# A decoder layer on one core: second tiles behind both attentions, the experts one group later

## The chip, the cores and the metric

The kernel runs on one core of a Trainium2 chip. The metric is the time of one execution on the device, in microseconds, and the median over several executions. TensorE (PE) multiplies and transposes, VectorE (DVE), ScalarE (ACT) and GpSimd (POOL) work elementwise, and SyncE (SP) issues every DMA of this kernel. PSUM, where TensorE writes, has 8 banks.

## The reference

One decoder layer on `x` of 64 sequences x 64 tokens x 128 features, in float32, with pre-normalisation:

```
x = x + self_attention(layernorm(x))       # 16 heads of 64, causal, Wq Wk Wv and proj
x = x + cross_attention(layernorm(x), ctx) # 16 heads of 8, keys and values from ctx
x = x + experts(layernorm(x))
# experts: scores = sigmoid(x gate_w'), 4 groups of 4, the best 2 groups, the best 4 experts in them,
#   weights normalised * 2.5; y = sum_e w_e * (silu(x w1_e') * (x w3_e')) w2_e', 16 experts of 96,
#   plus one shared expert of 96 without a weight
```

All 16 experts are computed for every token, and the weight of an expert that was not chosen is zero.

## The kernel before

The 4096 tokens are 16 groups of 256 (two tiles of 128 tokens, `NPAIR` = 2). A group passes through three parts. Part a is self attention: `a_ln`, `a_norm` (the norm), `a_xT` (transposes), `a_qk` (queries and keys, 8 pairs of heads), `a_v`, `a_s` (scores and softmax), `a_t` (probabilities transposed), `a_pv`, `a_zt` (copy), `a_pr` (projection, gives `X1`). Part b is cross attention: `b_ln`, `b_norm`, `b_xT`, `b_qk`, `b_kbd` (keys laid out in blocks), `b_s`, `b_t`, `b_v`, `b_pv`, `b_write` and `b_back` (a round through DRAM that reorders the result), `b_zt`, `b_o` (gives `X2`). Part c is the experts: `c_ln`, `c_norm`, `c_xT` (transposes to `x3T`, `x3_hi`, `x3_lo`), `c_lg` (logits), `c_route` (nine short links on VectorE that find the experts and their weights), `c_ct` (weights transposed to `combT`), `c_cb` (weights written to DRAM and read back spread over all partitions to `CB`), `c_gu` (13 chunks of 128 columns of both first products, TensorE, then ScalarE, VectorE twice and GpSimd, with three buffers `HB`), `c_dn` (13 chunks of the second product, all into one bank), `c_out` (adds `X2b`, a copy of `X2`, and gives `yo`, which goes out by DMA).

The order is written out by hand for each engine in `ORDERS` (L55). Each engine walks its list once per iteration; a word such as `c_gu.4-3` means chunk 4 of the group that is 3 behind. There are 16 + `LAG` iterations (`run`, L278), and a step whose group doesn't exist in an iteration is left out. So before there are 19 iterations, of which the first three have no full experts and the last three no self attention. `BANKS` (L87) gives every step its PSUM bank. An engine takes its steps strictly in the order of its list: a step that waits holds all behind it. The waits for a bank are counted by `before` and `wait_banks` (L255, L266) from the two tables.

The tiles that matter: `X1` is written by `a_pr` (L875) and read by `b_ln`, `b_norm` and, on GpSimd, by `b_xT` (L1116), which gives `X1b` = `X1` + bias. `X2` is written by `b_o` (L911), read by `c_ln`, which also copies it to `X2b` (L927), and by `c_norm`. `x3T`, `x3_hi`, `x3_lo` are written by `c_xT` (ScalarE L730, VectorE L934) and read by `c_lg` and all `c_gu`: ScalarE's `c_xT` waits till the group before has made its last `c_gu`.

Once, in the first iterations, the weights are split in a high and a low part. For `w13` (the experts' first products) VectorE does it at L1074, ahead of its first `c_ln` (L1078). TensorE starts with 14 products of the unit matrix (L634).

Of the kernel before, what the change touches and what calls it, by code (L numbers as in the profile page):

```python
# [12 lines left out]
P = 128  # L13
E = 128
# [52 lines left out]
        b_v.0-2 b_t.2-2 c_ct.0-3 c_gu.0-3 b_s.3-2 c_gu.1-3 a_xT.0 b_t.3-2 c_gu.2-3 c_gu.3-3 a_qk.0 c_gu.4-3  # L67
        a_qk.1 a_qk.2 a_qk.3 a_qk.4 c_gu.5-3 a_qk.5 a_qk.6 c_gu.6-3 a_qk.7 c_gu.7-3 c_gu.8-3 b_xT.0-1
        c_gu.9-3 a_s.0 c_gu.10-3 a_s.1 c_gu.11-3 b_qk.0-1 a_t.0 b_zt.0-2 c_gu.12-3 a_s.2 b_zt.1-2 a_t.1
        a_v.0 a_s.3 a_v.1 a_v.2 a_v.3 b_s.0-1 a_zt.0 a_t.2 c_xT.0-2 a_t.3 c_lg.0-2 a_zt.1 b_s.1-1 b_s.2-1  # L70
        b_t.0-1 a_zt.2 a_zt.3 b_t.1-1""",
    "vector": """
# [1160 lines left out]
```

## Time and profile before

| | |
|---|---|
| median of three executions | 842.65 us (839.99 to 845.27) |
| profiled execution, its own time | 838.66 us |
| span of its instructions | 836.6 us |
| mean granted TensorE clock | 0.968 |
| TensorE busy | 761.6 us, 91% |
| weight loads busy | 679.8 us, 81% |
| VectorE busy | 616.9 us, 74% |
| ScalarE busy | 444.5 us, 53% |
| GpSimd busy | 298.0 us, 36% |

A busy share is that of the whole span. The granted clock is given in shares of 2.4 GHz; it has two levels, 1.2 and 2.4. Busy times of TensorE overlap a little from one product to the next, as each is pipelined. The bracket at the end of a timeline row is the idle time of the engine just ahead and what ended it. An iteration's start is told here by its `a_xT` (L395), which is at 9.0, 45.6, 75.9, 119.5 us for the first four groups and at 688.9 for the last.

### The profile page before, as it was taken

To read this page: it belongs to the slowest core of one execution; us is meant where nothing else is said; L and a number is where in the kernel's file an instruction comes from. 1 tells how busy PE (TensorE), PEld (TensorE's weight loads), DVE (VectorE), ACT (ScalarE), POOL (GpSimd) and SP (SyncE) were. 2 spreads that over 40 slices of the span, in tenths; PEclk is the share of its full clock that TensorE was granted. 3 is DMA by queue.
4 is the path that set the end of the run, shared out by engine and by line. 5 is a ranking of instruction groups with operands and counts; after the bars stand their busy time and mean duration, and the time that the engine had idled before them with its cause. 6 is when DMAs were issued, how large, how long until landed. Compare 5 with 4: busy or idle time off the path is not lost.

```text
span 836.6 us, 27305 instructions
## 1 busy us (share of the span) xinstructions
PE 761.6 (91%) x10916; PEld 679.8 (81%) x10948; DVE 616.9 (74%) x1752; ACT 444.5 (53%) x1080; POOL 298.0 (36%) x413
## 2 busy tenths in 40 slices
PE   6679699999999999999999999999999999987846
PEld 5568489798988889898988988798888989786746
DVE  4545777969597886969787886969687796968454
ACT  5466546656455655647455655647454565624211
POOL 1212315334352514334351514334352523432304
PEclk9799999999999999999999999999999999998887
DMA  9200112131311213031311213030311213030302
GB/s 251 68 21 7 29 33 60 32 86 28 81 36 52 42 50 68 28 90 28 65 43 56 47 45 74 27 91 27 69 41 56 46 35 83 21 84 15 89 23 68
DMA packets 124525, 45.88 MB, mean 55 GB/s; under 512 B 75248, under 2 KB 123504, under 8 KB 124272
## 3 DMA queue, kind: packets, MB, share of 16 engines
q1 hardware_dynamic: 124400, 44.14, 21.6%
q8 instruction: 87, 1.43, 0.7%
q14 instruction: 38, 0.31, 0.1%
HBM read 39.65 MB, written 4.46 MB: 53 GB/s over the span
## 4 chain that ended last, share of the span: by engine, by line
PE 51%; DVE 23%; DMA 8%; SPq 6%; issue 5%; ACT 2%; POOL 2%; POOLq 0%; DVEq 0%; ACTq 0%
PE PS L576 11%; PE PS L387 6%; PE PS L389 6%; PE PS L388 6%; SPq L350 5%; DMA CB<-comb_dram 4%; PE PS L434 4%; DVE mxB L849 3%; DMA comb_dram<-combT 3%; PE PS L467 3%; DVE DB L853 3%; PE PS L505 2%; PE PS L443 2%; PE PS L485 2%; PE PS L414 2%
## 5 line engine op out<-in xcount | busy, mean ns | idle before, releaser
L1107 POOL TENSOR_TENSOR HB<-HB,CB 128x256 f32<-128x256 f32 x192 | 137.8, 734 | 264.3 <-DMA CB<-comb_dram 153.7
L758 ACT ACTIVATE HB<-PS 128x256 f32<-128x256 f32 (+1 forms) x208 | 80.0, 386 | 158.6 <-PE PS L576 113.6
L1008 DVE SCALAR_TENSOR_TENSOR HB<-HB,PS 128x256 f32<-128x256 f32 (+1 forms) x208 | 86.1, 414 | 87.9 <-ACT HB L758 86.4
L387 PE MATMUL PS<-x_hi,w_hi 128*128 128x256 f32 (+1 forms) x416 | 127.7, 307 | 18.2 <-ACT PTB L722 10.1
L576 PE MATMUL PS<-w2s,HB 128*128 128x128 f32 (+1 forms) x832 | 131.4, 292 | 13.8 <-POOL HB L1107 13.6
L576 PEld LDWEIGHTS PS<-w2s,HB 128*128 128x128 f32 (+1 forms) x832 | 112.5, 201 | 20.1 <-POOL HB L1107 19.7
L388 PE MATMUL PS<-x_hi,w_lo 128*128 128x256 f32 (+1 forms) x416 | 117.8, 283 | 0.0
L389 PE MATMUL PS<-x_lo,w_hi 128*128 128x256 f32 (+1 forms) x416 | 117.6, 283 | 0.0
L1088 POOL TENSOR_TENSOR rs<-ve,half 128x2 f32<-128x2 f32 x48 | 33.4, 695 | 196.4 <-DVE ve L823 195.0
L387 PEld LDWEIGHTS PS<-x_hi,w_hi 128*128 128x128 f32 (+1 forms) x416 | 79.6, 191 | 25.4 <-ACT PTB L722 13.7
L1010 DVE SCALAR_TENSOR_TENSOR HB<-PS,HB 128x256 f32<-128x256 f32 (+1 forms) x208 | 88.2, 424 | 7.2
L1127 POOL TENSOR_TENSOR DA<-DA,rA 128x512 f32<-128x512 f32 x64 | 66.6, 1045 | 58.1 <-DVE rA L872 58.1
L388 PEld LDWEIGHTS PS<-x_hi,w_lo 128*128 128x128 f32 (+1 forms) x416 | 79.8, 192 | 0.1
L389 PEld LDWEIGHTS PS<-x_lo,w_hi 128*128 128x128 f32 (+1 forms) x416 | 79.5, 191 | 0.0
L387 PE MATMUL PS<-xT_hi,wqk_hi 128*128 128x256 f32 x256 | 76.0, 297 | 2.8 <-ACT xT_hi L647 1.5
L654 ACT ACTIVATE KT<-PS,bqk 128x256 f32<-128x256 f32 x128 | 63.1, 493 | 19.6 <-PE PS L389 18.9
L388 PE MATMUL PS<-xT_hi,wqk_lo 128*128 128x256 f32 x256 | 73.0, 285 | 0.0
L389 PE MATMUL PS<-xT_lo,wqk_hi 128*128 128x256 f32 x256 | 72.8, 284 | 0.0
L655 ACT ACTIVATE QT<-PS,bqk 128x256 f32<-128x256 f32 x128 | 63.3, 495 | 0.0
L467 PE MATMUL PS<-wproj,zT 64*128 64x128 f32 x1024 | 61.5, 275 | 1.4 <-issue 1.2
L467 PEld LDWEIGHTS PS<-wproj,zT 64*128 64x128 f32 x1024 | 58.4, 188 | 3.4 <-issue 1.3
L849 DVE TENSOR_REDUCE mxA<-PS 128x8 f32<-128x512 f32 x64 | 43.6, 682 | 16.9 <-PE PS L434 16.9
(137 smaller groups left out, 1658.5 us busy)
## 6 DMA issues: line engine op xcount, KB each, us to landing
CB<-comb_dram SPq DMA_DIRECT2D x128, 96.0 KB, 2.6
CB<-comb_dram SPq DMA_DIRECT2D x128, 64.0 KB, 2.5
CB<-comb_dram SPq DMA_DIRECT2D x128, 32.0 KB, 2.4
xin<-in_x SPq DMA_DIRECT2D x16, 128.0 KB, 2.7
cin<-in_ctx SPq DMA_DIRECT2D x16, 128.0 KB, 2.6
xres<-in_x_hba SPq DMA_DIRECT2D x32, 64.0 KB
z_dram<-zc SPq DMA_DIRECT2D x32, 64.0 KB, 4.2
zr<-z_dram SPq DMA_DIRECT2D x32, 64.0 KB, 2.6
```

Of the source, the lines that this page charges most:

```text
L387: mm(o, w_hi, x_hi, start=True, stop=False)
L388: mm(o, w_lo, x_hi, start=False, stop=False)
L389: return mm(o, w_hi, x_lo, start=False, stop=True)
L467: last = mm(bank_of("a_pr", t)[:, 0:E], zT[d, r, :], wproj[d, r, :], start=(r == 0), stop=(r == NR - 1))
L576: last = mm(bank_of("c_dn", 0)[:, t * E:(t + 1) * E], HB[c % 3][0:m, t * P:(t + 1) * P], w2s[0:m, c, :], start=(c == 0 and t == 0), stop=( ...
L655: func(QT[:, j, :], b[:, 0:TG], ACT.Identity, bias=bqk[:, 0, j:j + 1])\
L758: func(HB[c % 3][0:m, :], bank_of("c_gu", c)[0:m, 0:TG], ACT.Tanh, scale=0.5)\
L849: red(mx[u % 2][:], S[:].rearrange("p (h k) -> p h k", k=SEQ), AX_X, ALU.max).then_inc(s_mx, 1)
L1008: stt(hb, hb, 1.0, o[0:m, 0:TG], ALU.add, ALU.mult).then_inc(dve_p1, 1)
L1010: stt(hb, o[0:m, TG:2 * TG], 0.5, hb, ALU.mult, ALU.mult).then_inc(free("c_gu", c), 1)
L1107: nc.gpsimd.tensor_tensor(HB[c % 3][:], HB[c % 3][:], CB[:, c, :], ALU.mult)\
L1127: nc.gpsimd.tensor_tensor(D, D, rA[:, u, :].unsqueeze(2).to_broadcast([P, HU, SEQ]), ALU.mult)\
```

## The change

There are now two tiles `X1` (by group modulo 2) and three tiles `X2` (modulo 3), and two sets of `x3T`, `x3_hi`, `x3_lo`. With them the waits for readers of `X1` and of the `x3` rows look one group further back, `X2b` and its copy with its semaphore are gone (`c_out` adds `X2` itself), and `b_o` waits that the group three before has left. The experts (`c_ct`, `c_cb`, `c_gu`, `c_dn`, `c_out`) are one group further behind, as are `c_ln`, `c_norm`, `c_xT`, `c_lg` and most of `c_route`; `LAG` is 4, so there are 20 iterations. The order of every engine and the table of banks are new. The warm-up has 6 products instead of 14.

```diff
 ORDERS = {
     "sync": """
-        a_s.0-1 a_ln.0 c_cb.0-3 c_cb.1-3 c_cb.2-3 c_cb.3-3 b_write.0-2 b_write.1-2 c_cb.4-3 b_back.0-2
-        b_back.1-2 c_out.0-3 b_ln.0""",
+        a_ln.0 c_cb.0-4 c_cb.1-4 c_cb.2-4 b_write.0-2 c_cb.3-4 c_cb.4-4 b_back.0-2 b_ln.0 a_s.0 b_write.1-2
+        b_back.1-2 c_out.0-4""",
     "tensor": """
-        c_ct.0-3 a_pr.0-1 a_xT.0 b_t.3-2 c_gu.4-3 c_gu.5-3 a_qk.0 b_pv.0-2 c_dn.0-3 c_dn.1-3 c_dn.2-3 a_qk.1
-        a_qk.2 a_qk.3 a_qk.4 a_qk.5 c_gu.6-3 a_qk.6 c_dn.3-3 a_qk.7 c_gu.7-3 c_dn.4-3 a_s.0 b_xT.0-1
-        c_dn.5-3 c_gu.8-3 c_gu.9-3 c_dn.6-3 c_dn.7-3 c_gu.10-3 c_gu.11-3 c_dn.8-3 a_s.1 b_qk.0-1 a_t.0
-        c_gu.12-3 b_zt.0-2 a_t.1 c_dn.9-3 b_o.0-2 b_zt.1-2 c_dn.10-3 a_v.0 b_o.1-2 c_dn.11-3 c_dn.12-3 a_v.1
-        a_v.2 b_s.0-1 a_v.3 a_pv.0 a_t.2 a_t.3 c_xT.0-2 b_t.0-1 c_lg.0-2 b_v.0-1 a_pv.1 b_t.1-1 c_gu.0-2
-        c_gu.1-2 c_gu.2-2 b_t.2-1 c_gu.3-2""",
+        c_gu.1-4 b_o.0-3 b_zt.1-3 c_ct.0-4 a_pv.1-1 b_o.1-3 b_t.2-2 b_t.3-2 c_gu.2-4 a_xT.0 a_pr.0-1
+        b_pv.0-2 c_xT.0-3 a_qk.0 a_qk.1 a_qk.2 a_qk.3 c_lg.0-3 c_gu.3-4 c_gu.4-4 a_qk.4 c_gu.5-4 a_qk.5
+        c_dn.0-4 c_dn.1-4 c_dn.2-4 c_gu.6-4 a_qk.6 c_gu.7-4 a_qk.7 c_dn.3-4 b_xT.0-1 c_dn.4-4 a_s.0 c_dn.5-4
+        a_v.0 c_gu.8-4 a_v.1 c_gu.9-4 c_gu.10-4 b_qk.0-1 c_dn.6-4 a_s.1 a_t.0 c_dn.7-4 a_t.1 b_v.0-1
+        c_dn.8-4 c_gu.11-4 c_gu.12-4 b_zt.0-2 c_dn.9-4 a_pv.0 b_s.0-1 c_dn.10-4 c_dn.11-4 a_v.2 a_v.3
+        c_dn.12-4 a_t.2 b_t.0-1 c_gu.0-3 a_t.3 b_t.1-1""",
...
     "vector": """
-        c_route.2-3 c_route.3-3 c_xT.0-3 c_route.4-3 c_route.5-3 c_route.6-3 c_route.7-3 c_route.8-3 a_ln.0
-        b_s.3-2 c_gu.0-3 a_norm.0 c_gu.1-3 a_pr.0-1 a_pr.1-1 a_xT.0 c_gu.2-3 b_pv.0-2 c_gu.3-3 c_gu.4-3
-        b_ln.0-1 c_gu.5-3 b_norm.0-1 c_gu.6-3 c_gu.7-3 a_s.0 a_s.1 c_gu.8-3 c_gu.9-3 a_t.0 a_t.1 c_gu.10-3
-        c_gu.11-3 a_s.2 a_s.3 c_gu.12-3 a_t.2 b_o.0-2 b_o.1-2 c_out.0-3 c_ln.0-2 a_t.3 b_s.0-1 c_norm.0-2
-        b_s.1-1 b_s.2-1 c_route.0-2 c_route.1-2""",
+        b_s.2-2 c_route.8-4 b_s.3-2 a_ln.0 b_o.0-3 b_o.1-3 a_norm.0 c_ln.0-3 c_gu.0-4 a_xT.0 c_norm.0-3
+        c_gu.1-4 a_pr.0-1 c_gu.2-4 a_pr.1-1 b_ln.0-1 b_pv.0-2 c_xT.0-3 c_route.0-3 c_route.1-3 c_route.2-3
+        c_route.3-3 c_route.4-3 b_norm.0-1 c_gu.3-4 c_gu.4-4 c_gu.5-4 c_route.5-3 c_gu.6-4 c_gu.7-4 a_s.0
+        a_s.1 a_t.0 c_gu.8-4 a_t.1 c_route.6-3 c_gu.9-4 a_s.2 a_s.3 c_gu.10-4 c_gu.11-4 a_t.2 c_gu.12-4
+        a_t.3 b_s.0-1 b_s.1-1 c_out.0-4 c_route.7-3""",
...
 }
-LAG = 3
+LAG = 4
 BANKS = {
-    "a_pr": "13", "b_pv": "5", "c_ct": "7", "c_dn": "4", "a_pv": "3602", "a_t": "1004", "a_v": "3641",
-    "a_xT": "5", "a_qk": "27627067", "a_s": "0327", "b_zt": "62", "b_o": "12", "b_t": "3467",
-    "b_v": "7", "b_xT": "2", "b_qk": "3", "b_s": "0725", "c_gu": "0246031657605", "c_xT": "1",
-    "c_lg": "0",
+    "a_pr": "43", "b_pv": "0", "c_ct": "2", "c_dn": "4", "a_pv": "5234", "a_t": "2164", "a_v": "5265",
+    "a_xT": "2", "a_qk": "26471061", "a_s": "1006", "b_zt": "16", "b_o": "16", "b_t": "1201",
+    "b_v": "3", "b_xT": "6", "b_qk": "7", "b_s": "1730", "c_gu": "5766352731506", "c_xT": "5",
+    "c_lg": "3",
 }
...
-        xh1, X1 = sb("xh1", [P, NPAIR, E]), sb("X1", [P, NPAIR, E])
+        xh1, X1 = sb("xh1", [P, NPAIR, E]), [sb(f"X1_{k}", [P, NPAIR, E]) for k in range(2)]
...
+        X2 = [sb(f"X2_{k}", [P, NPAIR, E]) for k in range(3)]
...
+        x3T = [sb(f"x3T{k}", [P, TG]) for k in range(2)]
+        x3_hi, x3_lo = ([sb(f"{n}{k}", [P, TG], F32R) for k in range(2)] for n in ("x3_hi", "x3_lo"))
...
-            for _ in range(14):
+            for _ in range(6):
                 mm(bank_of("a_xT", 0)[:, 0:P], ident[:], ident[:], start=True, stop=True)
...
             def c_xT(n, g):
                 act.wait_ge(pe_cxT, g + 1)
-                if due(g):
-                    act.wait_ge(pe_lg, g)
-                    act.wait_ge(pe_gu, NC * g)
+                if due(g - 1):
+                    act.wait_ge(pe_lg, g - 1)
+                    act.wait_ge(pe_gu, NC * (g - 1))
...
                 if p == 0:
                     dve.wait_ge(pool_xres, g + 1)
-                    if due(g):
-                        dve.wait_ge(pool_x1b, g)
-                    if due(g):
-                        dve.wait_ge(ln_xh[1], g)
+                    if due(g - 1):
+                        dve.wait_ge(pool_x1b, g - 1)
+                        dve.wait_ge(ln_xh[1], g - 1)
...
                 if p == 0:
                     dve.wait_ge(pool_x1b, g + 1)
-                    if due(g):
-                        dve.wait_ge(dve_x2b, g)
-                    if due(g):
-                        dve.wait_ge(ln_xh[2], g)
+                    if due(g - 2):
+                        wait_read(dve, "c_dn", 0, g - 3)
...
-                ln(2, X2, g)
-                if due(g):
-                    wait_read(dve, "c_dn", 0, g - 1)
-                nc.vector.tensor_copy(X2b[:], X2[:]).then_inc(dve_x2b, 1)
+                ln(2, X2[g % 3], g)
```

## Rows read from the trace of the kernel before

**Rows 1.** The page: span, and TensorE's busy tenths in 40 equal slices.
```profile
span 836.6 us, 27305 instructions
PE   6679699999999999999999999999999999987846
```

**Rows 2.** Windows: length, busy (x instructions) of PE, PEld, DVE, ACT, POOL; clock, DMA.
```profile
9.00:45.60 36.60, 25.66 (x411) 21.71 (x411) 17.75 (x30) 17.66 (x36) 6.55 (x10) 0.86 0.49 126
45.60:75.90 30.30, 25.81 (x471) 21.55 (x471) 17.71 (x44) 23.57 (x49) 9.21 (x12) 1.00 0.06 16
75.90:119.50 43.60, 34.79 (x576) 29.92 (x576) 31.80 (x87) 23.88 (x56) 9.92 (x13) 0.96 0.10 18
119.50:688.90 569.40, 552.47 (x8164) 494.61 (x8184) 452.44 (x1309) 325.71 (x804) 221.79 (x300) 0.99 0.22 52
405.40:452.20 46.80, 45.69 (x682) 40.81 (x682) 37.78 (x110) 27.11 (x67) 18.49 (x25) 1.00 0.22 53
...
732.50:771.60 39.10, 32.79 (x345) 29.58 (x344) 27.63 (x85) 13.05 (x34) 12.96 (x19) 0.91 0.22 52
771.60:809.20 37.60, 26.29 (x212) 24.26 (x212) 21.17 (x68) 7.42 (x21) 9.19 (x13) 0.82 0.23 54
809.20:836.60 27.40, 16.20 (x106) 15.36 (x106) 11.18 (x27) 4.92 (x14) 8.68 (x12) 0.84 0.21 63
```

**Rows 3.** Waits of TensorE's products, 119.5 to 732.5 us: total, times, longest.
```profile
PE PS L387 <- ACT PTB L722: 8.8, 13, 0.7
```

**Rows 4.** Timeline of VectorE, 791 to 818.2 us: start, length, instruction, idle before.
```profile
795.66 0.47 DVE L920 TENSOR_TENSOR X<-PS,X1b 128x128 f32<-128x128 f32 x2
796.54 0.42 DVE L1017 TENSOR_TENSOR yo<-PS,X2b 128x256 f32<-128x256 f32 x1 [0.41 <-PE PS L576]
...
807.60 0.19 DVE L995 SCALAR_TENSOR_TENSOR wsel_w<-ecnt,scr 128x32 f32<-128x32 f32 x1
...
808.45 0.19 DVE L1000 SCALAR_TENSOR_TENSOR wsel_w<-wsel_w,wsum 128x32 f32<-128x32 f32 x1
```

**Rows 5.** Timeline of all engines, 808 to 818.5 us.
```profile
809.22 0.26 ACT L751 COPY combT<-PS 32x128 f32<-32x128 f32 x1 [7.65 <-PE PS L559]
...
817.98 0.80 PE L576 MATMUL PS<-w2s,HB 128*128 128x128 f32 x2 [5.59 <-POOL HB L1107]
```

**Rows 6.** Timeline of all engines, 447.9 to 452.4 us.
```profile
447.92 0.48 DVE L815 BATCH_NORM_STATS2 st<-xin 128x6 f32<-128x128 f32 x2
448.06 0.49 PE L559 MATMUL PS<-ident,wsel_w 128*128 128x128 f32 x2
...
448.48 3.84 PE L467 MATMUL PS<-wproj,zT 64*128 64x128 f32 x64
...
448.80 0.69 DVE L849 TENSOR_REDUCE mxB<-PS 128x8 f32<-128x512 f32 x1
...
448.97 0.69 POOL L1088 TENSOR_TENSOR rs<-ve,half 128x2 f32<-128x2 f32 x1 [11.64 <-DVE ve L823]
449.52 0.69 DVE L853 TENSOR_TENSOR DB<-PS,mxB 128x512 f32<-128x512 f32 x1
...
450.91 0.60 DVE L828 TENSOR_SCALAR xh<-xin,mv,rs 128x128 f32<-128x128 f32 x2
```

**Rows 7.** Waits of TensorE's products, 9 to 119.5 us.
```profile
PE PS L443 <- POOL DA L1127: 4.3, 4, 3.0
PE PS L443 <- DVE DB L853: 4.0, 1, 4.0
```

**Rows 8.** Timeline of VectorE, 96 to 107 us.
```profile
96.80 4.26 DVE L1074 TENSOR_TENSOR w_lo<-w_in,w_hi 128x3264 fp32r<-128x3264 f32 x1
```

**Rows 9.** Windows, products with the tile `x_hi` alone: busy in one period.
```profile
405.40:452.20 46.80, 9.97 (x52) 1.00 0.22 53
```

**Rows 10.** Windows, line 443 alone (PE, PEld): four `a_t` in one period.
```profile
405.40:452.20 46.80, 2.29 (x16) 1.82 (x16) 1.00 0.22 53
```

**Rows 11.** Windows, line 457 alone (PE, PEld): two `a_pv` in one period.
```profile
405.40:452.20 46.80, 2.32 (x128) 2.05 (x128) 1.00 0.22 53
```

**Rows 12.** Timeline of all engines, 830 us to the end.
```profile
833.02 0.42 DVE L1017 TENSOR_TENSOR yo<-PS,X2b 128x256 f32<-128x256 f32 x1 [0.91 <-PE PS L576]
```

**Rows 13.** Waits of TensorE's products, 732.5 us to the end.
```profile
PE PS L545 <- DVE xh L828: 5.0, 2, 2.9
```

More of the change, by code:

```diff
@@ L62 @@
-        c_dn.5-3 c_gu.8-3 c_gu.9-3 c_dn.6-3 c_dn.7-3 c_gu.10-3 c_gu.11-3 c_dn.8-3 a_s.1 b_qk.0-1 a_t.0
-        c_gu.12-3 b_zt.0-2 a_t.1 c_dn.9-3 b_o.0-2 b_zt.1-2 c_dn.10-3 a_v.0 b_o.1-2 c_dn.11-3 c_dn.12-3 a_v.1
-        a_v.2 b_s.0-1 a_v.3 a_pv.0 a_t.2 a_t.3 c_xT.0-2 b_t.0-1 c_lg.0-2 b_v.0-1 a_pv.1 b_t.1-1 c_gu.0-2
-        c_gu.1-2 c_gu.2-2 b_t.2-1 c_gu.3-2""",
-    "scalar": """
[L67 to L71, printed above, removed]
@@ new lines @@
+        b_pv.0-2 c_xT.0-3 a_qk.0 a_qk.1 a_qk.2 a_qk.3 c_lg.0-3 c_gu.3-4 c_gu.4-4 a_qk.4 c_gu.5-4 a_qk.5
[3 more added lines that the diff above has]
+        c_dn.12-4 a_t.2 b_t.0-1 c_gu.0-3 a_t.3 b_t.1-1""",
+    "scalar": """
+        b_s.3-2 a_zt.2-1 a_zt.3-1 c_gu.0-4 b_t.2-2 a_xT.0 b_t.3-2 c_gu.1-4 c_gu.2-4 c_xT.0-3 a_qk.0 a_qk.1
+        a_qk.2 c_lg.0-3 a_qk.3 c_gu.3-4 c_gu.4-4 a_qk.4 a_qk.5 c_gu.5-4 a_qk.6 a_qk.7 c_gu.6-4 c_gu.7-4
+        b_xT.0-1 a_s.0 a_v.0 c_gu.8-4 a_s.1 b_qk.0-1 c_gu.9-4 a_v.1 c_gu.10-4 a_t.0 a_t.1 a_s.2 b_v.0-1
+        c_gu.11-4 b_zt.0-2 a_s.3 c_gu.12-4 a_zt.0 a_zt.1 a_v.2 b_s.0-1 a_v.3 b_s.1-1 a_t.2 b_t.0-1 a_t.3
+        b_t.1-1 b_s.2-1 b_zt.1-2 c_ct.0-3""",
@@ L78 @@
     "gpsimd": """
-        a_t.3-1 a_ln.0 a_s.0-1 b_xT.0-2 c_gu.0-3 c_gu.1-3 c_gu.2-3 c_gu.3-3 c_gu.4-3 b_ln.0-1 c_gu.5-3
-        c_gu.6-3 c_gu.7-3 c_gu.8-3 a_t.0 a_t.1 c_gu.9-3 c_gu.10-3 c_gu.11-3 b_kbd.0-1 b_kbd.1-1 a_t.2
-        c_ln.0-2""",
+        a_t.2-1 a_t.3-1 a_s.0-1 a_ln.0 c_ln.0-3 c_gu.0-4 c_gu.1-4 c_gu.2-4 b_ln.0-1 c_gu.3-4 c_gu.4-4
+        c_gu.5-4 c_gu.6-4 c_gu.7-4 a_t.0 c_gu.8-4 a_t.1 b_kbd.0-1 c_gu.9-4 b_kbd.1-1 c_gu.10-4 c_gu.11-4
+        b_xT.0-2""",
 }
-LAG = 3
+LAG = 4
@@ L551, in c_lg @@
                 for t in range(NPAIR):
-                    last = mm(bank_of("c_lg", 0)[:, t * NE:(t + 1) * NE], x3T[:, t * P:(t + 1) * P], gw[:],
+                    last = mm(bank_of("c_lg", 0)[:, t * NE:(t + 1) * NE], x3T[g % 2][:, t * P:(t + 1) * P], gw[:],
                               start=True, stop=True)
@@ L877, in a_pr @@
                     dve.wait_ge(pool_xres, g + 1)
-                    if due(g):
-                        dve.wait_ge(pool_x1b, g)
-                    if due(g):
-                        dve.wait_ge(ln_xh[1], g)
-                stt(X1[:, p, :], bank_of("a_pr", p)[:, 0:E], DH ** -0.5, xres[:, p, :], ALU.mult, ALU.add)\
+                    if due(g - 1):
+                        dve.wait_ge(pool_x1b, g - 1)
+                        dve.wait_ge(ln_xh[1], g - 1)
+                stt(X1[g % 2][:, p, :], bank_of("a_pr", p)[:, 0:E], DH ** -0.5, xres[:, p, :], ALU.mult, ALU.add)\
                     .then_inc(free("a_pr", p), 1)
@@ L886, in b_ln @@
                 wait_read(dve, "a_pr", NPAIR - 1, g)
-                ln(1, X1, g)
+                ln(1, X1[g % 2], g)
             def b_norm(n, g):
@@ L891, in b_norm @@
                     dve.wait_ge(pe_bxT, g)
-                norm(1, X1, xh2, g)
+                norm(1, X1[g % 2], xh2, g)
             def b_s(u, g):
@@ L931, in c_norm @@
                     dve.wait_ge(pe_cxT, g)
-                norm(2, X2, xh3, g)
+                norm(2, X2[g % 3], xh3, g)
             def c_xT(n, g):
                 dve.wait_ge(act_cxT, 2 * (g + 1))
-                tt(x3_lo[:], bank_of("c_xT", 0)[:, 0:TG], x3_hi[:].bitcast(F32), ALU.subtract)\
+                tt(x3_lo[g % 2][:], bank_of("c_xT", 0)[:, 0:TG], x3_hi[g % 2][:].bitcast(F32), ALU.subtract)\
                     .then_inc(free("c_xT", 0), 1)
@@ L1017, in c_out @@
                 tt(yo[:].rearrange("p t e -> p (t e)"), bank_of("c_dn", 0)[:, 0:TG],
-                   X2b[:].rearrange("p t e -> p (t e)"), ALU.add).then_inc(free("c_dn", 0), 1)
+                   X2[g % 3][:].rearrange("p t e -> p (t e)"), ALU.add).then_inc(free("c_dn", 0), 1)
             does = {"a_ln": a_ln, "a_norm": a_norm, "a_xT": a_xT, "a_s": a_s,
@@ L1120, in b_xT @@
                     wait_read(pool, "b_o", 1, g - 1)
[L1121 removed]
+                nc.gpsimd.tensor_tensor(X1b[:], X1[g % 2][:], bias_b[:], ALU.add).then_inc(pool_x1b, 1)
             def a_t(u, g):
```

16 lines of the change are left out of this document (6 added, 10 removed).

## The prediction

> **What bounds the kernel now.** I read the page's slices first [rows 1]: TensorE is busy nine tenths or more from the sixth slice to the thirty-fifth, and less at both ends. The windows [rows 2] say how much. The steady stretch from the fourth `a_xT` (119.5 us) to the sixteenth (688.9) is 12 periods of 47.45 us. The typical one lasts 46.8, with TensorE busy for 45.7 at a clock of 1.00, while VectorE is busy for 37.8, ScalarE for 27.1 and GpSimd for 18.5. So TensorE's own work bounds a period, and its waits amount to about 1.1 us. The largest is 0.7 us ahead of a `c_gu`, for a copy of `PTB` [rows 3]. Periods above 46.9 explain the rest up to 47.45; the clock is 0.99 over the stretch. The ends are another matter. Three starts take 110.5 us; the last three stretches, from one `combT` to the next and to the end, take 39.1, 37.6 and 27.4 us with 32.8, 26.3 and 16.2 of TensorE, at clocks of 0.91, 0.82 and 0.84 [rows 2].
>
> In those last stretches the timeline shows a chain [rows 4]: the last experts' `c_dn` releases `yo` at 796.54, and only then VectorE runs the norm of the next group, its transposes and its whole routing, up to `wsel_w` at 808.45. That is 12.1 us in which the experts of one group are over and the next one's can't be weighted. Then 9.3 us go until the first `c_dn` [rows 5]: weights out to DRAM and back by DMA, with TensorE idle for 5.6.
>
> **The change part by part.** The work on TensorE is the same to the instruction, except for 8 warm-up products fewer. They run before the first `a_xT` at 9.0, and what they save I put at nothing, since the first input, its norm and the weights come beside them (bounds: 0 to 2 us of the 9.0). What moves is the place of the work: the experts start one iteration later. Before, 3 iterations lacked full experts at the start and 3 lacked `a_` steps at the end, with 13 full ones between. After, it is 4, 4 and 12.
>
> Start. First iteration: 36.6 us, less 3.8 for `a_pr`, which now stands behind the next `a_xT` [rows 6], less 1.5, half of the 3.0 that `a_t.0` waits [rows 7], as two `a_v` now stand ahead of it: 31.3. Second: 30.3 as before. Third: 43.6, less four `c_gu` at 0.77 (9.97 / 13, [rows 9]), less the 4.0 wait behind the split of `w13` [rows 7, 8], less 2.0 for `c_xT`, `c_lg`, `c_ct` and part of the lost clock: 34.5. Fourth, which is new: 34.5, plus 4.3 because the split of `w13` (4.26 us on VectorE) now stands ahead of `c_ln`, `a_xT` and `c_norm` with nothing to cover it but `a_pr` [rows 6, 8], plus 1.6 for one `c_gu`, `c_xT` and `c_lg`: 40.4. With the 9.0 in front the fifth `a_xT` comes at 145.5. The fourth came at 119.5: **+26.0**. Bounds: 138 (the w13 split hidden, the lost clock not repeated) to 150.
>
> Middle. From the fifth `a_xT` to the sixteenth there are 11 periods instead of 12. Do they get shorter? The new banks take away the wait for `PTB` (`c_gu.3` no longer has the bank of a `b_t` just ahead of it), worth 0.7. In their place stands a new order in the opening of a period. Between the last `c_dn` and `a_xT` TensorE now has six groups of four transposes (0.57 each by their busy time, 2.29 / 4, [rows 10], less where they are pipelined, so 0.4), three `c_gu` (0.77), `a_pv` (1.1: 2.32 / 2, [rows 11]), `c_ct` (0.4) and small ones (0.5), some 6.7 us. VectorE in that time must run `c_out` 0.42 [rows 12], the last links of the routing 1.04 (807.60 to 808.64, [rows 4]), two softmax shifts of 1.35 (0.69 and 0.69 back to back), the norm 1.05, two `b_o` 0.5 [rows 4] and `a_norm` 0.6 [rows 6]: 6.3 us, and 0.7 of the square root on GpSimd runs beside `b_o`. The cover is 0.4 us. `a_pr` (3.8 us), which covered the norm before, no longer does. I take 0.2 us of new waits, so 0.5 saved in each period: 11 at 46.95 are 516.5 against 569.4: **-52.9**. Bounds per period: 46.2 (no wait at all) to 48.5 (the cover misses by 2). The read back of the experts' weights has more room than before: `c_dn.0` stands behind `a_pr`, `b_pv`, six `a_qk` and four `c_gu`, some 15 us, against the 9.3 that it took [rows 5]. The copy of `X2` on VectorE (L927) goes, 0.3 us, at nothing: VectorE isn't the bound. SP gets the same DMAs; `a_s.0` (`xres`) and `b_ln` (`cin`) are only moved within an iteration, each a 1 to 3 us transfer with over 10 us ahead of its reader.
>
> End. Since the last `c_dn` closes 6.7 us, and with its own tail 7.1, ahead of `a_xT`, the experts of group 11 are out 39.7 us after the sixteenth `a_xT`. From there four intervals from one `c_out` to the next remain. First: the rest of group 15's self attention, its cross attention and the experts of group 12, the same load as the stretch of 39.1 us with 32.8 busy [rows 2]; without the serial routing about 34. Second: experts of 13 beside `b_t` and `b_pv`: 26.3 busy [rows 2] plus 1.7 of waits, 28. Third: the experts alone, with the routing of group 15 run beside them. Its floor is a latency: `wsel_w` at 808.64 to `yo` at 833.02 [rows 4, 12] is 24.4, plus 0.42 and 1.04 as above, 26, and I take 27. Last: 26 and the 3.2 us after `yo` up to the end of the span, 29.3. The sum is 39.7 + 118.3 = 158.0, against 147.7 (836.6 - 688.9): **+10.3**. Bounds: 150 to 172.
>
> Sum: 26.0 - 52.9 + 10.3 = -16.6 us, on the profiled execution's own 838.66, which gives 822; its span is 836.6. The three runs have a median of 842.65, 4.0 above it, so the forecast as a median is 826.0. The same by another way: the full period that is given up (47) comes back as an iteration that needs 40 at the start, of which 26 is net, and as 10 at the end, where 24 us of serial routing (12.1 twice) go.
>
> **The clock in the tail.** The granted clock was 1.00 in the full period and 0.82 to 0.84 in the last two stretches, where TensorE waited up to 2.9 and 5.6 us between bursts [rows 2, 5, 13]. The Trainium skill (TensorE: Matmul & The Clock Gate, HAM oscillation) says that a kernel which alternates short bursts of matmuls with waits for DMA falls back to the half clock after every wait, and that the loss is the throttled time times one half. That speaks against this change, which makes more stretches of experts alone; what it would make of the time is rival C, 842 instead of 826. The trace agrees in part: the clock falls there, but to 0.82 and not to 0.5.
>
> **Rivals.** A. Both ends come out at their lower bounds and the new order has no wait: periods of 46.5 (another 5), the start at 141, the end at 154: 812 us. For it: the only waits of the steady stretch that are named have gone. Against: some transfer or bank always costs something. 0.12.
>
> B. The opening of the period waits for `a_xT`: VectorE is 1.6 us late at `c_out`, the cover of 0.4 is gone and each of 11 periods has 1.2 more: 839 us. For it: two softmax shifts stand right before `c_out`. Against: VectorE has 9 us free in a period. 0.10.
>
> C. The clock: with 0.65 instead of 0.82 in the last three intervals, 26.3 busy becomes 33.2, and likewise for the other two, together +16: 842 us. For it: the clock falls where TensorE waits [rows 2]. Against: with a wait of 5.6 us the last stretch still had 0.84. 0.08.
>
> D, the other side: VectorE is so late in the opening that everything queued behind it moves. Its place is `b_s.2`, ahead of the last link of the routing, on which `c_ct` waits, and behind `c_ct` the whole of TensorE's queue. If `b_s.0` and `b_s.1` (2.7 us) and the two `c_gu` instructions of a chunk (0.9) still have to run when the last `c_dn` ends, 3.6 us come, 3.2 beyond the cover, 35 over 11 periods: 861 us. It decides from 2.3 us per period on, where the gain of 25 us above +1% is used up. Against: 37.8 of 46.8 busy, and `b_s` stands 3 us of products ahead of the last `c_dn`. 0.06.
>
> E. The change doesn't do what it says: routing still runs behind `c_out`, so that the end costs 43.6 + 39.1 + 2 x 37.6 + 27.4 = 185 instead of 158: 853 us. Against: the new list has the links of routing between the experts' chunks, and the doubled `x3` rows free them. 0.04.
>
> **How the numbers follow.** About 1% is what a measurement of this kernel can tell from no change, here 834.2 and 851.1. The forecast of 826 has 0.60, with A faster by more than that: 0.72. B and C are within: 0.18. D and E are slower: 0.10. The bounds of the terms (start -7 to +5, middle -8 to +17, end -8 to +14) hardly all fall on one side. The range goes from 809, which takes in A, to 845, which takes in B and C, and leaves out D and E.
>
> **What will show it.** The fifth `a_xT` near 145; the span between two `a_xT` 46.5 to 47.3 in the middle; no wait of L387 for `PTB`, a short one, if any, of L395 for `xh`; the last three `yo` 28, 27 and 26 us apart and not 38; in the last stretch again a wait of about 5 us for `CB`. Wrong would be: periods at or above 48, a wait at L559 or L395 over 1 us in each, or `yo` over 33 us apart at the end.

## Result and the profile after

The changed kernel takes **798.08 us** (median of 4 runs, 796.75 to 798.98). The kernel before, timed beside it, takes 842.35 (4 runs, 839.99 to 845.27). The ratio is 0.9457 with a 95% interval of 0.9424 to 0.9490: 44.3 us or 5.4% faster. The forecast was 826.0, from 809 to 845. So the direction came as said, but the gain is nearly three times the 16.6 us forecast, and the time lies outside the range. The profiled execution took 798.5 us with a span of 796.4. One of the runs below, 850.49 us in experiment 3, was slow by a state of the chip and doesn't enter the ratio there.

The page of the changed kernel (span, busy time by engine, TensorE and its clock in 40 slices), to be held against [rows 1]:

```profile
span 796.4 us, 27206 instructions
...
PE 742.3 (93%) x10932; PEld 670.8 (84%) x10932; DVE 619.6 (78%) x1736; ACT 440.2 (55%) x1080; POOL 302.4 (38%) x413
...
PE   5788998999999999999999999999999999998876
...
PEclk9799999999999999999999999999999999999899
```

The low slices of TensorE at the right end of [rows 1], 7846, have become 8876. At the left the first seven slices are 5788998 where they were 6679699. The windows show how much each part takes. They are cut at the `a_xT` of each iteration and, from 679.90 on, at each `yo`; the columns are those of [rows 2]:

```profile
5.90:41.40 35.50, 23.75 (x348) 18.37 (x346) 18.80 (x31) 17.41 (x35) 6.49 (x10) 0.86 0.71 159
41.40:72.80 31.40, 27.38 (x482) 22.14 (x474) 17.78 (x44) 24.49 (x51) 8.52 (x11) 1.00 0.05 15
72.80:105.50 32.70, 30.24 (x544) 24.83 (x544) 18.99 (x48) 21.34 (x51) 9.16 (x12) 1.00 0.13 23
105.50:141.10 35.60, 32.79 (x570) 27.97 (x571) 30.49 (x84) 23.25 (x56) 10.21 (x13) 1.00 0.12 21
141.10:641.30 500.20, 489.68 (x7504) 451.57 (x7503) 416.80 (x1188) 295.04 (x738) 206.71 (x275) 1.00 0.23 55
322.40:367.70 45.30, 44.43 (x684) 41.06 (x683) 37.72 (x110) 26.77 (x68) 18.80 (x25) 1.00 0.23 55
...
679.90:714.40 34.50, 33.07 (x422) 30.72 (x420) 27.61 (x84) 14.97 (x40) 13.08 (x19) 0.95 0.25 59
714.40:742.40 28.00, 24.13 (x225) 20.75 (x223) 23.57 (x70) 10.19 (x26) 10.04 (x14) 1.00 0.34 73
742.40:768.50 26.10, 22.64 (x146) 20.32 (x145) 20.02 (x63) 6.09 (x18) 9.48 (x13) 0.87 0.24 67
768.50:796.40 27.90, 18.17 (x132) 16.83 (x131) 12.15 (x33) 4.92 (x14) 8.64 (x12) 0.94 0.25 68
```

| part | before | forecast | after | after less forecast |
|---|---|---|---|---|
| start, up to the fifth `a_xT` | fourth at 119.5 | 145.5 | 141.1 | -4.4 |
| middle, `a_xT` to `a_xT` | 12 x 47.45 | 11 x 46.95 = 516.5 | 11 x 45.47 = 500.2 | -16.3 |
| end, from the sixteenth `a_xT` | 147.7 | 158.0 | 155.1 | -2.9 |
| span | 836.6 | 820.0 | 796.4 | -23.6 |

Seven tenths of the miss lie in the middle. The other 4 us between 826.0 and 798.1 are the distance from the profiled execution to the median. It was 4.0 before and is -0.4 after.

The row of the typical period already holds the puzzle. Nearly the same count of products (684 and 682), at the same clock of 1.00, show 44.43 us of busy time where [rows 2] show 45.69. The forecast had taken those 45.69 for TensorE's own work.

Waits of TensorE's products in the steady stretch after, 141.1 to 641.3 us (total, times, longest), to be held against [rows 3]:

```profile
PE PS L444 <- DVE HB L1005: 9.5, 11, 0.9
PE PS L515 <- DVE X L918: 0.9, 2, 0.7
```

The wait for `PTB` is gone. A new one of 0.9 us in each period stands ahead of an `a_t`.

### The profile page after: what moved, and what is told of

It is laid out like the page before. It is cut to its first block, busy times and chain, and to the rows that moved or that the text cites. A ratio compares the mean times of both kernels' runs of the same rounds, so it can differ in the third digit from the quotient of the medians.

```text
span 796.4 us, 27206 instructions
## 1 busy us (share of the span) xinstructions
PE 742.3 (93%) x10932; PEld 670.8 (84%) x10932; DVE 619.6 (78%) x1736; ACT 440.2 (55%) x1080; POOL 302.4 (38%) x413
## 3 DMA queue, kind: packets, MB, share of 16 engines
q1 hardware_dynamic: 124400, 44.14, 23.6%
## 4 chain that ended last, share of the span: by engine, by line
PE 53%; DVE 23%; issue 7%; ACT 6%; DMA 4%; POOL 3%; SPq 3%; POOLq 0%; DVEq 0%; ACTq 0%
PE PS L468 8%; PE PS L577 6%; PE PS L388 6%; PE PS L390 6%; PE PS L389 6%; PE PS L528 4%; DVE HB L1003 3%; PE PS L458 3%; DVE mxA L850 3%; DVE smA L870 3%; DVE HB L1005 3%; PE PS L515 2%; PE PS L444 2%; DVE e_gt L985 2%; DVE e_gt L981 2%
## 5 line engine op out<-in xcount | busy, mean ns | idle before, releaser
L577 PE MATMUL PS<-w2s,HB 128*128 128x128 f32 (+1 forms) x832 | 126.7, 286 | 6.6 <-POOL HB L1101 6.0
L577 PEld LDWEIGHTS PS<-w2s,HB 128*128 128x128 f32 (+1 forms) x832 | 109.4, 194 | 20.8 <-POOL HB L1101 10.8
L1121 POOL TENSOR_TENSOR DA<-DA,rA 128x512 f32<-128x512 f32 x64 | 68.7, 1079 | 84.4 <-DVE rA L873 84.4
L668 ACT ACTIVATE DA<-DA 128x512 f32<-128x512 f32 x64 | 40.6, 635 | 43.8 <-DVE DA L854 43.8
```

What stands on the lines that cost most here:

```text
L577: last = mm(bank_of("c_dn", 0)[:, t * E:(t + 1) * E], HB[c % 3][0:m, t * P:(t + 1) * P], w2s[0:m, c, :], start=(c == 0 and t == 0), stop=( ...
L1121: nc.gpsimd.tensor_tensor(D, D, rA[:, u, :].unsqueeze(2).to_broadcast([P, HU, SEQ]), ALU.mult)\
```

## Experiments

Each median is that of the kernel named; each ratio is to the kernel before on the same chip, with its 95% interval. "Typical period" is the time from one `a_xT` to the next that most periods of the steady stretch share, 46.8 before and 45.3 after. The mean lies above it (47.45 and 45.47), since some periods are longer.

**1. The tiles alone**. The kernel before gets `X1` twice, `X2` three times and `x3T`, `x3_hi`, `x3_lo` twice. It keeps its own lists, banks, lag and warm-up.

```
-        xh2, X1b, X2 = sb("xh2", ...), sb("X1b", ...), sb("X2", ...)
+        xh2, X1b = sb("xh2", [P, NPAIR, E]), sb("X1b", [P, NPAIR, E])
+        X2 = [sb(f"X2_{k}", [P, NPAIR, E]) for k in range(3)]
...
+        x3T = [sb(f"x3T{k}", [P, TG]) for k in range(2)]
```

> The kernel before with the new tiles alone (two X1, three X2, two sets of x3 rows, no copy of X2), its own order, banks, lag of 3 and 14 warm-up products. Theory of order (the tiles only make the new order possible): no change, 838 to 844 us, period 46.8. Theory of tiles (waits for readers of X1 and of the x3 rows cost something by themselves): at least 1 us per period, 830 us or less.

Measured: 839.08 (10 runs), 0.9976 (0.9947 to 1.0005), typical period 46.8. The tiles alone bring nothing that can be measured. They only make the new order possible.

**2. The warm-up alone.** The kernel before with 6 products instead of 14 ahead of the first `a_xT`.

```
-            for _ in range(14):
+            for _ in range(6):
```

> The kernel before with 6 warm-up products instead of 14, nothing else. Theory one (the first transposes stood behind the warm-up, which runs at the low clock): the first a_xT comes at about 6.0 instead of 9.0 us and the whole kernel is 3 us shorter, 839 us. My prediction's value: nothing, 842, because the first input, its norm or the weights come next; then only a wait for the weights takes the place.

Measured: 842.86 (10 runs), 0.9999 (0.9972 to 1.0025). The first `a_xT` starts at 5.9 instead of 9.0, but the first iteration then lasts 39.4 us instead of 36.6. Two of the waits of its first 45 us, the first of which is 0.2 in the kernel before:

```profile
PE PS L387 <- ACT QT L655: 2.0, 1, 2.0
...
PE PS L387 <- DVE xT_lo L843: 1.8, 1, 1.8
```

The second of them is 1.0 before. The 3 us are given back, as the forecast's "nothing" had it.

**3. The bank alone.** The kernel before with bank 3 for the third `b_t`, so that no `c_gu` right behind it needs the bank that `PTB` is copied from.

```
-    "b_t": "3467"
+    "b_t": "3437"
```

> The kernel before with the third b_t in bank 3 instead of bank 6, so that c_gu.3 no longer waits for the copy of PTB. Theory of hidden waits (a wait of up to some 0.2 us disappears in the tail that the trace draws behind every product, so the named 0.68 us is 0.9): period shorter by 0.9 us, 12 us in all, about 830 us. Theory of named gaps: 0.68 per period, 9 us, about 833. Theory that another wait takes its place (wsel_w, on which c_ct waits right behind): under 0.3 per period, 839 or more.

Measured: 840.54 (10 runs, 835.57 to 850.49), 0.9976 (0.9947 to 1.0004), typical period 46.8. The wait of 0.7 us is gone, and the period is no shorter. Waits of TensorE's products between 172 and 690 us:

```profile
PE PS L559 <- DVE wsel_w L1000: 11.1, 11, 1.0
PE PS L387 <- ACT zT L680: 2.3, 11, 0.2
```

A wait of `c_ct` (L559) for the last link of the routing has taken its place, 1.0 us in each of 11 periods. Two chains reached the closing of the period about equally late. The row that named only `PTB` hid the other.

**4. The way of the experts' weights through DRAM.** The kernel before without the reads from DRAM that spread the weights to `CB` (the small write of `combT` to DRAM stays). `HB` is multiplied with the constant tile `bias_a`, so the experts' weights are left out of the result.

```
-                    if c % CM == 0:
-                        pool.wait_ge(s_cb[c // CM], 16 * SPREAD * (g + 1))
-                    nc.gpsimd.tensor_tensor(HB..., HB..., CB[:, c, :], ALU.mult)
+                    nc.gpsimd.tensor_tensor(HB..., HB..., bias_a[:]..., ALU.mult)
```

> The kernel before without the weights' way over DRAM: the experts' hidden rows are multiplied by a constant tile of the same shape in place of the weights, and the DMAs that spread the weights are left out (the small write to DRAM stays). Left out: 24 DMAs per group and the wait for them. Theory of hidden waits: the first three c_dn of a period, 2.1 us when paced by GpSimd, take 1.3, so the period falls by 0.5 to 0.6 us, though no row names a wait of TensorE there; each of the last three stretches gets 5 to 8 us shorter: 842 - 7 - 18 = 817 us. Theory of named gaps: the period stays at 46.8, only the tail falls: 824 us. If the lost clock of the steady stretch (four dips) comes from that paced stretch, it also goes, another 4 us.

Measured: 811.50 (4 runs), 0.9637 (0.9603 to 0.9672). The typical period falls to 46.36, by half a microsecond, and the end from 147.7 to 131.0 us. No period of the middle loses clock, and the mean falls from 47.45 to 46.38. The half microsecond can be seen in the kernel before. This is its timeline of TensorE, 454.3 to 459.6 us (start, length, instruction):

```profile
455.16 2.05 PE L527 MATMUL PS<-Vc,PTB 128*64 128x18 f32 x64
457.14 2.08 PE L576 MATMUL PS<-w2s,HB 128*128 128x128 f32 x12
458.97 0.36 PE L387 MATMUL PS<-xT_hi,wqk_hi 128*128 128x256 f32 x1
```

And that of the changed kernel, 335 to 337.5 us:

```profile
335.70 1.50 PE L577 MATMUL PS<-w2s,HB 128*128 128x128 f32 x12
336.96 0.37 PE L388 MATMUL PS<-x_hi,w_hi 128*128 128x256 f32 x1
```

The same 12 products of `c_dn.0` to `c_dn.2` start 1.83 us ahead of what follows them before, and 1.26 us after. In the kernel before they come at the pace at which GpSimd delivers `HB`, and GpSimd had waited 5.31 us for `CB`. TensorE draws this as busy time: a wait shorter than the tail drawn behind a product doesn't appear as one.

**5. Both chains at once.** The bank of experiment 3, and the routing without its tie rule: three links of 128x512 on VectorE become tiny ones.

```
-                    tt(e_eq[:], other, own, ALU.is_equal)
...
-                    link(tt(e_eq[:], e_eq[:], lower, ALU.mult))
-                    link(tt(e_gt[:], e_gt[:], e_eq[:], ALU.add))
+                    link(nc.vector.memset(gate[:], 0.0))
```

> The kernel before with the third b_t in bank 3 (no wait for the copy of PTB) and, on top, routing shorter by its rule for ties: three VectorE instructions of 0.62, 0.43 and 0.43 us in the chain from the logits to wsel_w become tiny ones. Left out: the order among exactly equal scores. Theory of the closing chain (a period of the kernel before ends by the routing of the next group, x3T to wsel_w to c_ct, a few hundredths of a us behind the wait for PTB): now both are gone, the period falls by 0.9 to 1.3 us, 12 to 16 in all, 827 to 830 us. Theory of work (TensorE is at its work, and waits only change their name): the period stays at 46.7 and the time at 840.

Measured: 825.66 (4 runs), 0.9801 (0.9747 to 0.9854), typical period 45.45. A window of a typical period:

```profile
494.20:539.70 45.50, 45.16 (x683) 40.79 (x683) 36.24 (x110) 27.09 (x67) 18.42 (x25) 1.00 0.22 55
```

The bank alone was worth 0.0 us a period. Here 1.4 go.

**6. The shorter routing alone**, with the old bank.

> The kernel before with the shorter routing alone (as in the run above, the order among exactly equal scores is left out). Theory of the closing chain: the wait for the copy of PTB still holds the period, so no more than 0.3 us per period, 838 to 842 us; in the last three stretches, where routing stands alone, 1.3 us each. Theory that VectorE's load bounds the period: 1.3 us per period, 825 us.

Measured: 836.14 (10 runs), 0.9934 (0.9909 to 0.9959), typical period 46.6. So the routing alone is worth about 0.2 a period, the bank alone 0.0 and both together 1.4. The wait for `PTB` stays, 0.7 us in each of 11 periods:

```profile
PE PS L387 <- ACT PTB L722: 7.4, 11, 0.7
```

In the end this kernel did not bring what was expected. The last `yo` stand at 758.79, 797.10 and 833.30, so 38.3 and 36.2 apart against 38.8 and 36.5 before: 0.5 and 0.3 us where 1.3 was expected of each. What holds those intervals instead was not looked for.

**7. The changed kernel, with an `a_t` in another bank.** The wait of 0.9 us at L444 stands before the second `a_t`, which takes bank 1 from a `c_gu` that VectorE has not read yet.

```
-    "a_t": "2164"
+    "a_t": "2764"
```

> The kernel after with a_t.1 in bank 7 instead of bank 1, where it waited 0.87 us in each period for VectorE's reading of c_gu.9. Theory of hidden waits: the period falls from 45.3 by 1.0 us to 44.3, 12 us in all, 786 us. Theory that another wait takes its place at once, as with the copy of PTB in the kernel before: under 0.3 us per period, 795 to 798 us.

Measured: 794.53 (4 runs), 0.9451 (0.9415 to 0.9486). A second time it gave 795.66 (6 runs), beside 797.33 for the changed kernel on the same chip, with ranges that overlap (792.7 to 797.9 and 792.9 to 799.7). The typical period is 45.15. Only 0.15 of the 0.9 us is gained: the theory of hidden waits wanted 786, and its rival, that another wait takes the place, came true. Waits from 140 to 640 us:

```profile
PE PS L388 <- DVE DA L854: 4.0, 11, 0.4
```

Again the next wait was just behind: a `c_gu` now waits 0.4 for a bank from which VectorE reads scores.

**8. Banks for three steps** (`a_t` as above, the twelfth `c_gu` to bank 1, the first `b_zt` to bank 0).

> The kernel after with a_t.1 in bank 7, c_gu.11 in bank 1 and b_zt.0 in bank 0, so that neither waits for VectorE's reading of another step right before (with a_t.1 alone moved, 0.4 us of the wait showed up at c_gu.11, which shared a bank with a_s.1). Theory (each of these waits is a matter of a bank and not of a chain): the period goes from 45.15 to 44.6, 789 us. Rival (VectorE's chain of softmax, routing and experts between a_s.1 and c_dn.9 sets this stretch): 45.1 as before, 794 us, the wait at a step behind.

Measured: 798.82 (4 runs), 0.9472 (0.9453 to 0.9491), typical period 45.2; the theory wanted 789 and its rival 794. The changed kernel itself gave 797.13 on that chip. The same wait is now 0.6 instead of 0.4:

```profile
PE PS L388 <- DVE DA L854: 6.3, 11, 0.6
```

The theory that a bank held this period falls. VectorE's queue as a whole is late there, whatever bank is waited for.

**9. One link of the routing later in VectorE's queue.** The changed kernel with `c_route.6` behind `c_gu.9` and not ahead of it.

```
-a_s.1 a_t.0 c_gu.8-4 a_t.1 c_route.6-3 c_gu.9-4 a_s.2
+a_s.1 a_t.0 c_gu.8-4 a_t.1 c_gu.9-4 c_route.6-3 a_s.2
```

> The kernel after with the seventh link of routing (three VectorE instructions, 2.3 us together, of which one takes 1.15 us beside GpSimd and took 0.43 before) behind c_gu.9 instead of ahead of it. Theory: it is this link that makes the reading of c_gu.9 late, so the wait of 0.87 us at a_t.1 goes and the time is that of the run with bank 7, 786 us. Rival: the link is in the way of a_s.2 then, and TensorE waits at a_t.2 instead, 795 us or more. If the 1.15 us is due to GpSimd's transfer of the same moment, the length of that instruction changes with its place.

Measured: 803.55 (4 runs), 0.9554 (0.9516 to 0.9591), typical period 45.5: some 6 us slower than the changed kernel. The wait at L444 is gone, but now a `c_gu` waits twice in a period, and not the `a_t.2` that the rival had named (141.1 to 641.3 us):

```profile
PE PS L388 <- DVE DA L854: 7.8, 22, 0.4
```

**10. The changed kernel without the way through DRAM.** The edit is that of experiment 4.

> The kernel after without the weights' way over DRAM, as in the same run of the kernel before: the experts' rows are multiplied by a constant tile and the DMAs that spread the weights are left out. Theory (after the change the weights have come long before the first c_dn of a full period, so the change itself bought the 0.5 us that the kernel before gained here): the period stays at 45.3 within 0.1, and only the last three stretches fall, by 2, 5 and 5 us: 785 us. Rival (the DMAs' traffic slows both kernels alike): 0.4 us per period here too, 780 us.

Measured: 792.22 (4 runs), 0.9390 (0.9366 to 0.9414), typical period 45.3, end 150.8 instead of 155.1. In the period nothing changes. The half microsecond that experiment 4 took out of the old order is not there in the new one, where `c_dn.0` stands far behind the read of `CB`. The end fell by 4 us and not by the 12 expected.

**11. `c_dn.0` to `c_dn.2` two `a_qk` later in the kernel before.** This gives them the room by order alone.

```
-a_qk.0 b_pv.0-2 c_dn.0-3 c_dn.1-3 c_dn.2-3 a_qk.1 a_qk.2
+b_pv.0-2 a_qk.0 a_qk.1 c_dn.0-3 c_dn.1-3 c_dn.2-3 a_qk.2
```

> The kernel before with TensorE's b_pv, a_qk.0, a_qk.1 ahead of the first three c_dn, instead of a_qk.0, b_pv ahead and a_qk.1 behind. So the c_dn come 0.7 us later and no longer right behind the 64 small products of b_pv. Theory of the paced stretch (c_dn waits there for weights from DRAM, partly unseen; a late arrival also lets the clock fall): half to all of 0.5 us per period and the dips of the clock in the steady stretch: 831 to 837 us. Rival (dips are chance): 838 to 842 us, with three or four dips as before.

Measured: 840.03 (8 runs), 0.9961 (0.9941 to 0.9981). The typical period is 47.07, longer by 0.25, since in most periods an `a_qk` behind them now waits for VectorE (150 to 640 us):

```profile
PE PS L387 <- DVE HB L1010: 3.1, 7, 0.6
```

The mean over the steady stretch is 47.2 against 47.45, as no period lost clock: that half of the theory came, the shorter period did not. This neither shows nor refutes the half microsecond.

**12. All three terms taken out of the kernel before**: bank, shorter routing, no way through DRAM.

> The kernel before with the third b_t in bank 3, routing without its rule for ties, and without the weights' way over DRAM (the rows are multiplied by a constant tile). Left out: the order among equal scores and the weights. Theory that the two hidden terms add up: period 46.85 - 1.4 - 0.5 = 44.95 us, so the old order without them is as short as the new one (45.3); with no dips of the clock the time is 811.5 - 17 = 795 us. Rival (they overlap, or TensorE's work in the old order is longer than in the new): 45.4 us or more, 801 us or more.

Measured: 795.05 (4 runs), 0.9462 (0.9422 to 0.9501), typical period 45.06, no period with a lost clock. Expected were 795 and 44.95. The terms add up: 1.35 (experiment 5) and 0.44 (experiment 4) make 1.79, and the period fell by 1.74. That the time is near the changed kernel's is chance: there are 12 periods of 45.1 in the middle here, where the changed kernel has 11 of 45.5, and the end lasts 128.8 us, not 155.1, without the way through DRAM. A window of a typical period:

```profile
394.80:439.90 45.10, 44.76 (x683) 40.63 (x683) 36.40 (x109) 27.18 (x67) 18.59 (x25) 1.00 0.11 20
```

**13. The changed kernel with experiment 7's bank and the shorter routing.**

> The kernel after with a_t.1 in bank 7 and routing without its rule for ties (left out: the order among equal scores), which takes 0.6, 0.6 and 1.15 us from VectorE, the last two right ahead of c_gu.9. Theory (after the bank change VectorE's chain between a_s.1 and c_dn.9 holds the period at 45.15): 44.5 us per period, 786 us. Rival (TensorE's work holds it): 45.1, 793 us.

Measured: 781.31 (4 runs), 0.9300 (0.9264 to 0.9337), typical period 44.25; expected were 786:

```profile
315.90:360.20 44.30, 44.19 (x682) 41.10 (x684) 35.98 (x109) 26.60 (x67) 18.40 (x25) 1.00 0.23 56
```

Here 2.2 us of VectorE's work (three links of 0.68, 0.60 and 1.15 that became memsets of 0.06), 1.6 of them right ahead of `c_gu.9`, took 0.9 out of the period. So it is VectorE's queue, more than a bank, that holds the changed kernel's period.

The changed kernel itself was timed twice more, beside these. It gave 797.13 (4 runs), 0.9460 (0.9435 to 0.9485), and 797.33 (6 runs), 0.9486 (0.9449 to 0.9523); both had typical periods of 45.3. Expected of these two, and of experiment 7's repeat:

> The kernel after, unchanged, timed once more on this chip beside the run with three banks. All theories: 796 to 799 us, typical period 45.3, no fallen clock between the fifth and the sixteenth a_xT.

> The kernel after, unchanged, beside the next run on the same chip. All theories: 796 to 799 us, typical period 45.3.

> The kernel after with a_t.1 in bank 7, once more. Theory (0.15 us per period, as its profile showed, and a little at the start): 794 to 796 us, 0.3% below the kernel after. Rival (the 3.5 us between them were chips and chance): 796 to 799 us.

Of all kernels that compute the whole, the changed one with experiment 7's bank had the lowest time. Its lead of 0.2 to 0.3% over the changed kernel is not settled.

## Why the prediction was right or wrong

**The step that failed** is in its first paragraph: "So TensorE's own work bounds a period, and its waits amount to about 1.1 us." From it came the term of 0.5 us saved a period, and the lower bound of 46.2 "(no wait at all)". Measured is 45.3 for the typical period and 45.47 in the mean; with one bank moved and the routing shorter in the new order it was 44.25 (experiment 13). TensorE's busy time in [rows 2] was not its own work. It fell from 45.69 to 44.43, and to 44.19 in experiment 13, for the same products. Short waits stood inside it. The wait for `PTB` shows how, in the timeline of TensorE of the kernel before, 438 to 450 us:

```profile
445.75 0.60 PE L514 MATMUL PS<-ident,DB 128*128 128x128 f32 x4
447.02 0.38 PE L387 MATMUL PS<-x_hi,w_hi 128*128 128x256 f32 x1 [0.68 <-ACT PTB L722]
```

The four products start 0.11 us apart, the last at 446.07, and each is drawn 0.27 long. From that last start to the next product it takes 0.95 us; in experiment 3, where nothing is waited for there, it takes 0.03. So the wait costs 0.92, of which the row shows 0.68. Counted from start to start, the 16 products of `b_t` take 3.12 us of a period before, 2.20 in experiments 5 and 12, and 1.50 in the new order.

What the 1.98 us per period (47.45 less 45.47) are made of, by the runs:

- The closing of the period: **1.35 us** (experiments 3, 5, 6). The forecast saw 0.7 for `PTB` and gave 0.2 back. The routing's last link was as late, and neither row nor sum had it. The new order moves both: eight of the nine links of the routing run in the iteration ahead of their experts, and the `c_gu` behind `b_t` have other banks.
- The first three `c_dn` at the pace of `CB`: **0.44** (experiments 4, 10). The prediction named the edit, "more room than before", and put it at nothing. It looked only for waits under that name and found them small.
- Single longer periods: **0.48**. The mean lay 0.65 above the typical period before and lies 0.17 above it after. Three periods with a lowered clock (below) make 0.47 of the 0.65. The prediction had them as "periods above 46.9 explain the rest". It took its 0.5 off the mean of 47.45, so it kept them whole.
- Against these, what the new order costs on balance: **0.24**, the distance from 45.06 in experiment 12 to 45.3. That it is near the forecast's 0.2 of new waits is luck. The new wait at L444 alone costs 1.0: from the start of the product before it to that of the `a_t` it takes 1.14 us, and 0.11 without a wait. A wait of a `c_gu` for the copy `zT`, named 0.2 in experiment 3 and worth 0.45 from start to start, was left in experiments 5 and 12 and is gone in the new order. The other 0.3 or so isn't traced here.

The first two were measured together as 1.74 in experiment 12, and the last is a remainder, so the sum (1.74 + 0.48 - 0.24 = 1.98) closes by construction. By the means the same is 47.45 to 46.38 for the way through DRAM, with the clock that goes with it (experiment 4), 1.07; from there to 45.11 for the closing (experiment 12), 1.27; and 0.37 back. So the largest single miss is the term that the prediction put at nothing, 1.07 a period, ahead of the closing, 1.27 where it had 0.7. Over 11 periods the forecast missed 16.3 us. The new order was not undone part by part. That it is what takes out the first term is inferred from the waits that are gone and from this sum; for the second, experiment 10 shows that nothing of it is left.

**Start.** Forecast +26.0, measured 141.1 - 119.5 = +21.6. The warm-up brought the first `a_xT` to 5.95 instead of 9.0. The iterations then lasted 35.5, 31.4, 32.7 and 35.6 against 31.3, 30.3, 34.5 and 40.4. The first is longer than forecast because it gives the warm-up back and keeps its other waits: TensorE is idle in it for 11.8 us, and was for 10.9 before, though `a_pr` has left it. This is its largest wait (5 to 141.1 us):

```profile
PE PS L614 <- DVE wsum_p L1033: 4.3, 1, 4.3
```

Before, the same wait was 3.1. "Nothing" for the warm-up was right in the sum of the first iteration. But the two terms taken off that iteration (3.8 and 1.5) did not come in full: it ends at 41.4, where the forecast had 9.0 + 31.3 = 40.3. The fourth iteration was the larger miss, 4.8 us. The prediction had "nothing to cover it but `a_pr`" for the split of `w13`. The timeline of TensorE after, 103 to 114 us:

```profile
105.53 0.44 PE L396 MATMUL PS<-ident,xh 128*128 128x128 f32 x2 [0.38 <-DVE xh L829]
105.90 3.84 PE L468 MATMUL PS<-wproj,zT 64*128 64x128 f32 x64
109.67 2.05 PE L528 MATMUL PS<-Vc,PTB 128*64 128x18 f32 x64
```

VectorE's split runs from 105.40 for 3.55 us, not 4.26, and TensorE has `a_pr` and `b_pv` in that time, 5.9 us without a gap. TensorE is idle for 2.8 us of this iteration and for 2.5 of the one before it, so the 4.3 us cost some tenths at most. That was the lower bound of 138 in the prediction, taken in part.

**End.** Forecast 39.7 + 34 + 28 + 27 + 29.3 = 158.0, measured 155.1. `yo` stand on VectorE at:

```profile
679.97 0.42 DVE L1011 TENSOR_TENSOR yo<-PS,X 128x256 f32<-128x256 f32 x1
714.49 0.41 DVE L1011 TENSOR_TENSOR yo<-PS,X 128x256 f32<-128x256 f32 x1
742.46 0.42 DVE L1011 TENSOR_TENSOR yo<-PS,X 128x256 f32<-128x256 f32 x1 [0.80 <-PE PS L577]
```

and then at 768.51 and 792.87. That is 38.7 after the sixteenth `a_xT`, then 34.5, 28.0, 26.05 and 24.4, and 3.5 to the end of the span. Every interval but the last is within 1 us. The serial routing of [rows 4] is gone, as foreseen, and the last interval has the floor of 24.4 that the prediction worked out for the third. The wait for `CB` in the last stretch came as 3.3 us of TensorE, not 5:

```profile
PE PS L577 <- POOL HB L1101: 6.0, 7, 3.3
```

**Rivals.** A (812) had the start at 141, the end at 154 and periods of 46.5. Its ends are what happened, and its period, "no wait", was bound by the same reading of busy time. B and D did not come: no wait of L396 (`a_xT`) or L560 (`c_ct`) is among the rows of the steady stretch. C did not come either. The granted clock in the last four stretches was 0.95, 1.00, 0.87 and 0.94. Cut at the `yo` as well, the kernel before has 0.96, 0.87 and 0.81 in its last three intervals. The 0.82 that the prediction held against a fall to one half is the mean of a stretch in which the clock went between its two levels. The rule of the Trainium skill (TensorE: Matmul & The Clock Gate, HAM oscillation) that alternating short bursts with DMA waits costs the full clock did not speak against this change here: TensorE's longest wait of the tail fell from 5.6 to 3.3 us, and the clock rose. E is refuted by the `yo` of the end.

**The dips of the clock in the middle.** The kernel before had three periods of 48.5 to 48.8 us with a lower clock, experiments 2 and 5 four, 6 three, 1 two, 3 one, and 4, 11 and 12 none. In the new order no kernel had one. In such a period of the kernel before (213.8 to 262.6) the first `c_dn` waited 0.76 us for `HB`, that is for GpSimd and the weights in `CB`, and the clock of the 3 us around it was 0.67 (timeline, then window):

```profile
219.51 2.76 PE L576 MATMUL PS<-w2s,HB 128*128 128x128 f32 x12 [0.76 <-POOL HB L1107]
219.00:222.00 3.00, 2.49 (x13) 2.33 (x13) 1.50 (x5) 1.48 (x4) 1.85 (x4) 0.67 0.47 132
```

All 17 such periods of these six kernels are alike in this: the first `c_dn` waited for `HB`, by 0.35 to 1.48 us, and the clock fell within that wait or up to 1.5 us behind it. Fifteen other periods of the old order had such a wait, of 0.37 to 1.09 us, and kept the clock. Kernels in which `c_dn` doesn't wait so (4, 12 and all of the new order) had no fall. So in these runs no clock was lost in the middle without such a wait; why some such waits are followed by a fall and others not stays open.

## What to carry to other kernels

Busy time of TensorE divided by the period is no lower bound for the period. Hold the same row of instructions against a denser place of the same trace (here 12 products, 2.08 or 1.50 us) before calling it its own work. To see a short wait, count from the start of the last product ahead of it to the start of the next, not from the drawn end. Where the largest wait of a period is removed, look for the second chain that arrives within that wait: alone the two were worth 0.0 and 0.2 us, together 1.4. And a step that is moved behind more work is worth what it paced, not only what it was seen to wait.
